# Two batches in flight instead of one: a whole small network woven into two lanes

## The edit

The loops go. Each engine's program is now one straight stream, merged from two lanes. A lane owns two batches, 4 PSUM banks, and its own working tiles and semaphores; it runs both front stages, then all layers of its first batch, then all layers of its second. Every piece of a stage is a generator that yields a planned time before each group of instructions; `woven` merges the two lanes' groups on each engine by these times, when the program is built. On the chip the order is then fixed. The second lane begins 100 us later in the plan.

To fit half the memory, stages change too. Scan steps work on two halves of 372 columns in single PSUM banks, where a step had 744 columns in two. The attention scores of the layers f0 and f1 come from float32 operands in strips of 32 rows, one per head, where three bf16 parts were stacked to 96 rows; minus the row maximum is added to the queries and takes a column of the product, where rows were placed by DMA. Norms take the inverse root on POOL by a power, where ACT took a square root and DVE a reciprocal.

```diff
+LASTS = dict(s0=96.5, x0=14.0, f0=141.5, m0=47.0, a1=38.8, b1=23.0, f1=53.0, m1=61.0, a2=52.0, f2=138.0, s3=81.0, t3=82.0, f3=50.0)
+FRONT = ("s0", "x0")
+LAYERS = ("f0", "m0", "a1", "b1", "f1", "m1", "a2", "f2", "s3", "t3", "f3")
+LANES = 2
+PLAN = [[(n, 2 * k + i) for names in (FRONT, LAYERS) for i in range(2) for n in names] for k in range(LANES)]
+BEGIN = (0.0, 100.0)
+def woven(*programs):
+    ahead = {k: next(p) for k, p in enumerate(programs)}
+    while ahead:
+        k = min(ahead, key=lambda i: (ahead[i], i))
+        at = next(programs[k], None)
+        if at is None:
+            del ahead[k]
+        else:
+            assert at >= ahead[k] - 1e-6, (k, at, ahead[k])
+            ahead[k] = at
...
+            def enter(e, i):
+                now[0] = i
+                if i >= 2:
+                    e.wait_ge(go, i - 1)
+                    e.drain()
+            def leave(e, i):
+                e.drain().then_inc(arrive[i % 2], 1)
+            def singles(lo, hi):
+                return [PS[:, 4 * lk + i, :] for i in range(lo, hi)]
...
-                pe.wait_ge(S(f"{tag}_parts"), s + 1)
-                for n in range(NH):
...
-                        for i in range(3):
-                            ins = pe.matmul(ps[32 * i:32 * i + 32, c, 0:CH], identb[:, 32 * n:32 * n + 32],
-                                            strips(s)[i][:, cols(c)], start=True, stop=True)
...
-                                ins = pe.matmul(ps[0:P0, m, 0:wd], Q6[0:96, e * NH + n, tcols(i)],
-                                                K6[0:96, n, kc * CH:kc * CH + wd], start=True, stop=True)
+                                r = slice(32 * (2 * p + m), 32 * (2 * p + m) + 32)
+                                ins = pe.matmul(ps[0:P0, m, 0:wd], QF[e][r, tcols(i)],
+                                                KF[r, kc * CH:kc * CH + wd], start=True, stop=True)
...
+            def pool_norm(pool, n, tag):
+                pool.wait_ge(S(tag + "_var"), 1)
+                pool.tensor_tensor(st_rstd[:, 0:n], st_var[:, 0:n], minus_half[:, 0:n], ALU.pow).then_inc(S(tag + "_rstd"), 1)
...
-                dve.tensor_tensor(ps, ps, A0["Bm"][:, :], ALU.mult)
...
-                dve.tensor_tensor_scan(RS[k % 2][:, :], RA[k % 2][:, :], ps, 0.0, ALU.mult,
-                                       ALU.add).then_inc(S("a0_scanned"), 1)
+                for u in range(32):
+                    yield u0(u)
+                    k, c = divmod(u, 2)
...
+                    dve.tensor_tensor(ps[:, 0:CH], ps[:, 0:CH], A0["Bm"][:, cols(c)], ALU.mult)
...
+                    dve.tensor_tensor_scan(RS0[k % 3][:, cols(c)], RA0[k % 2][:, cols(c)], ps[:, 0:CH],
+                                           RS0[k % 3][:, CH - 1:CH] if c else 0.0, ALU.mult,
+                                           ALU.add).then_inc(S("a0_scanned"), 1)
...
+            def program(e, layers):
+                for i, (n, b) in enumerate(plan):
+                    yield starts[i]
+                    enter(e, i)
+                    yield from layers[n](e, b)
+                    leave(e, i)
...
-            with pe.Fori(0, NIT) as it:
-                ffn0_pe(pe)
-                attn1_pe(pe)
-                part_over(pe, it + (NIT + 1))
...
+            woven(*(z["pe"](pe) for z in lanes))
```

More of the change, by code:

```diff
@@ L193, in audio_tower @@
[L193 to L202, removed]
@@ L270, in tcols, with tok, twice @@
             return slice(t * P0, (t + 1) * P0)
[L274 to L279, removed]
+        def tok(ps, n):
+            return ps[0:P0, 0:TB * n].rearrange("p (t n) -> p t n", n=n)
+        def twice(z):
+            return z[:, :, :].rearrange("p t (two f) -> p t two f", two=2)
@@ L350, in act_empty @@
-        def act_empty(act, A, dst, rows, func=ACT.Identity, scale=1.0, bias=0.0, signal=None):
-            for c in range(NC):
-                ps, w = A.get()
-                act.wait_ge(A.full, w)
-                act.activation(dst[0:rows, cols(c)], ps[0:rows, 0:CH], func, scale=scale, bias=bias).then_inc(A.free, 1)
-            if signal:
-                act.drain().then_inc(S(signal), 1)
-        def pe_tokens(pe, A, terms, n):
-            for b in range(NB):
+                dve.tensor_reduce(s, sqv, AX.X, ALU.add)
@@ new lines, in pe_turn, with pe_project @@
+            def pe_turn(pe, A, src, f, ready):
+                if ready:
+                    pe.wait_ge(S(ready), 1)
+                for c in range(NC):
+                    ps, w = A.put()
+                    if w > 0:
+                        pe.wait_ge(A.free, w)
+                    for k in range(CT):
+                        ins = pe.transpose(ps[0:f, tcols(k)], src[:, c * CT + k, 0:f], P("ident")[0:P0, 0:P0])
+                    ins.then_inc(A.full, 1)
+            def pe_project(pe, A, weights, src, rows):
+                for c in range(NC):
+                    ps, w = A.put()
+                    if w > 0:
+                        pe.wait_ge(A.free, w)
+                    pe.matmul(ps[0:rows, 0:CH], weights, src[:, cols(c)], start=True, stop=True).then_inc(A.full, 1)
@@ L362, in pe_tokens, with act_empty @@
+            def act_empty(act, A, dst, rows, func=ACT.Identity, scale=1.0, bias=0.0, signal=None):
+                for c in range(NC):
+                    ps, w = A.get()
+                    act.wait_ge(A.full, w)
+                    act.activation(dst[0:rows, cols(c)], ps[0:rows, 0:CH], func, scale=scale, bias=bias).then_inc(A.free, 1)
+                if signal:
+                    act.drain().then_inc(S(signal), 1)
+            def pe_tokens(pe, A, terms, n):
                 ps, w = A.put()
@@ L448, in conv_pair, with pe_back @@
-        def conv_pair(copy, k):
-            d = PAIRS[k][1]
-            copy(xP[k][0:D, :], xT[0:D, 0:XW])
-            copy(xP[k][D:2 * D, :], xT[D:2 * D, d:d + XW])
-        def conv_act(act):
-            A = chan("conv_turned", None)
-            for c in range(NC):
+            def pe_back(pe, A, src, rows, n, ready):
+                pe.wait_ge(S(ready), 1)
+                ps, w = A.put()
+                if w > 0:
+                    pe.wait_ge(A.free, w)
+                for j in range(TB):
+                    ins = pe.transpose(ps[0:P0, j * n:(j + 1) * n], src[0:rows, tcols(j)], P("ident")[0:rows, 0:rows])
+                ins.then_inc(A.full, 1)
@@ L457, in conv_act, with s0_act @@
+            def s0_act(act, b):
+                yield at(1)
+                A = chan("conv_turned", None)
+                for c in range(NC):
+                    ps, w = A.get()
+                    act.wait_ge(A.full, w)
+                    act.activation(xT[:, cols(c)], ps[:, 0:CH], ACT.Identity).then_inc(A.free, 1)
+                yield at(2)
                 ps, w = A.get()
                 act.wait_ge(A.full, w)
-                act.activation(xT[:, cols(c)], ps[:, 0:CH], ACT.Identity).then_inc(A.free, 1)
@@ new lines, in s0_act, with x0_act, s0_dve @@
+                act.wait_ge(S("a0_dt"), 1)
+                for k in range(16):
+                    yield u0(2 * k - 2)
+                    if k >= 2:
+                        act.wait_ge(S("a0_scanned"), 2 * k - 2)
+                    act.activation(RA0[k % 2], A0["dt"], ACT.Exp, scale=nA0[:, k:k + 1]).then_inc(S("a0_decay"), 1)
+            def x0_act(act, b):
+                yield at(9)
+                act_empty(act, chan("sx_turned", None), t(0), D, signal="sx_xT")
+            def s0_dve(dve, b):
+                yield at(0)
+                dve.memset(xT[:, LX:], 0.0)
+                dve.drain().then_inc(S("conv_padded"), 1)
+                yield at(4)
+                dve.wait_ge(S("conv_xT"), 1)
+                for k in range(1, len(PAIRS)):
+                    conv_pair(dve.tensor_copy, k)
+                dve.drain().then_inc(S("conv_pairs"), 1)
+                yield at(17)
+                Y = chan("conv_out", None)
@@ new lines, in s0_pool, with x0_pool, s0_sp @@
+            def s0_pool(pool, b):
+                yield at(19)
+                pool_norm(pool, T, "a0")
+                for k in range(16):
+                    yield u0(2 * k + 1.8)
+                    pool.wait_ge(S("a0_scanned"), 2 * k + 2)
+                    pool.tensor_tensor(RS0[k % 3], RS0[k % 3], A0["Cm"], ALU.mult).then_inc(S("a0_read"), 1)
+            def x0_pool(pool, b):
+                yield at(6)
+                pool_norm(pool, T, "sx")
+            def s0_sp(sp, b):
+                if b % 2 == 0:
+                    yield at(5)
+                    sp.wait_ge(S("conv_xT"), 1)
+                    conv_loads(sp, b + 1)
@@ L734, in attend_pe @@
+                            if not diag:
+                                ins.then_inc(SA.full, 1)
+                        if diag:
+                            for ps in both:
+                                for m in range(2):
                                     ins = pe.matmul(ps[0:P0, m, wd - P0:wd], identb[0:P0, 0:P0], maskqk[:, :],
```

(229 more changed lines are left out.)

3122 lines of the change are left out of this document (1524 added, 1598 removed).

## The computation

```python
h = dilated_conv(x)                          # 8 taps, K*64 -> 64
h = h + mamba0(layernorm(h))                 # scan over tokens, 128 channels, 16 states
h = h + headwise_attention_ffn(h)            # 4 heads x 4 experts of queries, causal, gate
h = h + linear_attention_mlp(h)              # 8 heads, rank 4, gelu MLP
h = h + rope_attention_moe(h)                # 4 causal heads, then top 2 of 8 experts, silu
h = h + dense_attention(h)                   # one head, 64 wide
h = h + tree_ffn(h)                          # 255 nodes, path weights @ (255 x 4096), then . x
h = h + bidirectional_mamba(h)               # two scans, forward and reversed, 16 states each
h = h + moe(h)                               # top 2 of 8 experts, gelu
```

## The kernel as it stood

| quantity | before |
|---|---|
| median of 3 runs | 3777.55 us (3776.82 to 3783.8) |
| profiled execution, own time | 3781.96 us |
| its span | 3780.1 us |
| mean granted TensorE clock | 0.725 |
| busy: PE, PEld | 2523.7 us (67%), 1433.1 us |
| busy: DVE, ACT, POOL | 2001.9 us (53%), 1181.1 us (31%), 591.2 us (16%) |
| instructions | 33730 |

### One profiled run, no edit

How to read it: one execution, slowest core, us unless ns; L and a number is a source line. 1 busy time by engine, 2 the same in 40 slices (tenths; PEclk the granted TensorE clock), 3 DMA queues, 4 the chain that set the end, 5 groups by cost and what they waited for, 6 DMA issues and landing times.

```text
span 3780.1 us, 33730 instructions
## 1 busy us (share of the span) xinstructions
PE 2523.7 (67%) x11740; PEld 1433.1 (38%) x11740; DVE 2001.9 (53%) x3604; ACT 1181.1 (31%) x1864; POOL 591.2 (16%) x327
## 2 busy tenths in 40 slices
PE   6666567676675685547856775785677665566566
PEld 3333244343343353324434433443443242233324
DVE  5555882363463454523355345435534766757486
ACT  3333214224323333222022102202311534445353
POOL 3222700000000000000400040041004322214032
PEclk9677668567586576567867786786778787768677
DMA  3000000000000000000000000000000000000000
GB/s 119 4 4 0 0 1 1 1 2 1 1 1 1 1 2 1 36 9 1 0 1 1 0 1 1 1 0 1 1 0 0 1 1 2 0 2 0 2 0 2
DMA packets 10997, 19.28 MB, mean 5 GB/s; under 512 B 9449, under 2 KB 9689, under 8 KB 9945
## 3 DMA queue, kind: packets, MB, share of 16 engines
q1 hardware_dynamic: 10840, 17.29, 1.3%
HBM read 16.17 MB, written 0.76 MB: 4 GB/s over the span
## 4 chain that ended last, share of the span: by engine, by line
PE 41%; DVE 32%; DVEq 9%; issue 6%; ACT 6%; DMA 2%; PEldq 2%; PEld 1%; ACTq 1%; SPq 1%; POOL 1%; POOLq 0%; another core or an unknown queue 0%
DVE mx L819 6%; PE psum L348 6%; PE psum L1670 4%; PE psum L1671 4%; DVE SCB L1897 4%; PE psum L367 4%; DVEq L1896 3%; PE psum L761 3%; PE psum L776 3%; PE psum L339 2%; DVEq L580 2%; DVE SCB L581 2%; ACT FB L355 2%; DMA FB<-MR 1%; DVE bn L279 1%
## 5 line engine op out<-in xcount | busy, mean ns | idle before, releaser
L1733 POOL TENSOR_TENSOR FB<-FB 124x2048 f32<-124x2048 f32 (+4 forms) x60 | 111.5, 1859 | 2186.7 <-DVEq L1719 2179.9
L1854 POOL TENSOR_TENSOR SCB<-SCB,FB 128x744 f32<-128x744 f32 x128 | 225.8, 1764 | 592.7 <-DVE SCB L1897 565.5
L348 PE MATMUL psum<-FB,weights 64*128 64x372 f32 (+5 forms) x432 | 261.6, 774 | 62.0 <-ACT FB L1817 23.6
L320 ACT ACT_TABLE_LOAD x120 | 154.0, 1283 | 430.8 <-SPq L2135 426.0
L819 DVE TENSOR_REDUCE mx<-psum 124x2 f32<-124x248 f32 (+2 forms) x360 | 244.2, 754 | 16.3 <-PE psum L734 16.2
L806 ACT ACTIVATE SCB<-psum 124x744 f32<-124x744 f32 x360 | 214.1, 652 | 120.3 <-PE psum L764 104.9
L731 PE MATMUL psum<-FB 96*124 96x124 bf16 (+2 forms) x720 | 198.0, 379 | 39.3 <-DVE mx L819 28.7
L1897 DVE TENSOR_TENSOR_SCAN SCB<-SCB,psum 128x743 f32<-128x743 f32 x128 | 217.8, 1701 | 11.5 <-issue 1.8
L1772 PE MATMUL psum<-Hb,selbn 96*128 96x372 bf16 (+2 forms) x512 | 125.3, 377 | 140.2 <-DVE SCB L1897 118.8
L761 PE MATMUL psum<-FB 99*124 99x372 bf16 x720 | 159.6, 316 | 68.5 <-DMA FB<-MR 64.1
L1781 PE MATMUL psum<-SCB,weights 128*128 128x372 f32 x512 | 194.7, 504 | 15.2 <-POOL SCB L1854 15.2
(11 more groups left out here) (367 smaller groups left out, 4943.1 us busy)
## 6 DMA issues: line engine op xcount, KB each, us to landing
weights<-pack_dram SPq DMA_DIRECT2D x3, 1497.0 KB, 16.7
tree_w<-selectors_dram SPq DMA_DIRECT2D x1, 2048.0 KB, 10.7
tree_w<-w2s_dram SPq DMA_DIRECT2D x1, 2048.0 KB
tree_w<-w2s_dram SPq DMA_DIRECT2D x1, 2032.0 KB
tree_w<-ups_dram SPq DMA_DIRECT2D x1, 1920.0 KB, 9.9
vtok<-x_dram SPq DMA_DIRECT2D x8, 186.0 KB
tree_w<-selectors_dram SPq DMA_DIRECT2D x1, 960.0 KB, 6.3
weights<-pack_dram SPq DMA_DIRECT2D x1, 790.0 KB, 4.3
```

The lines of the kernel that those rows point to most:

```text
L348: pe.matmul(ps[0:rows, 0:CH], weights, src[:, cols(c)], start=True, stop=True).then_inc(A.full, 1)
L1854: pool.tensor_tensor(RC[k % 2], RS[k % 2], CS[k % 2], ALU.mult).then_inc(S(f"a3{dn}_read"), 1)
```

## A guess before measuring

The prediction took DVE as the bound: 1950 us of work plus about 340 us of drains gave about 2290 us; about 100 us for lone-lane ends made 2390 us, rounded to 2400 us, range 2130 to 2760 us.

## On the chip

New time over old: 1.0671, so slower.

The change made the kernel slower: 4031.74 us median of 4 runs (4027.45 to 4041.6) against 3778.72 us, a ratio of 1.0671 with a 95% interval of 1.0648 to 1.0694. The profiled execution has a span of 4027.9 us and a mean granted clock of 0.703 (before 3780.1 us and 0.725).

What follows compares the result with a forecast made beforehand.

Steps and rivals of the forecast that it cites:

- the second lane fills idle time: Whole kernel: one batch's dependences bound it, no engine is full; a second lane fills idle stretches, moving the bound to the fuller engine.
- the score products were counted as even: Attention scores: the four heads' float32 products in separate row strips cost the same as the bf16 stacks they replace.
- The sum: Whole kernel: DVE work 1950 us, drains about 340 us, lone-lane ends about 100 us, giving 2390 us, rounded to 2400 us.
- case for a slower kernel: Woven lanes: fixed order stalls both, half the PSUM buffers hide nothing, lanes take turns; about 3850 us, slower given 0.04.
- the clock: PE: busier with two lanes, so nearer 2.4 GHz more often than the mean granted clock of 0.725.
- the bound: Whole kernel: DVE bounds at about 2290 us with drains; PE comes second, close behind.
- 340 us of drains: DVE's queue, 9% of the chain: DVE runs in order, so waiting for one lane's drain blocks the other; about 340 us stays.
- about 1830 us: PE: its 2524 us of busy time at mean clock 0.725, scaled to full clock.
- DVE's own work: DVE: 2002 us busy before; strip splitting goes, halved scan steps add some fixed cost; estimated 1950 us in all.

## Review

### Why the prediction was wrong

The prediction was 2400 us, and the kernel takes 4032 us. That the second lane fills idle time was right, but the gain was sized too large; what the prediction left out or counted as even was larger than that gain.

**The main cause.** The stages that were rewritten so that two lanes fit are 1044 us slower on their own, and weaving them gives back 794 us; the difference is the slowdown of about 250 us. With the lanes one after the other, the same instructions took 4826 us, against 3779 us before the change and 4032 us woven. Most of the 1044 us lies in the headwise attention: its two passes over one batch took about 300 us in turn where they took 120 us before, some 180 us for each of four batches. The rotary attention took 75 us where it took 34 to 36 in three of the four batches. The two last scans with the experts behind them took 277 us where they took 212 us; that this part comes from their halved steps is argued, no run tried it.

**The step that failed first: the score products were counted as even.** The sum took the float32 scores in strips of 32 rows for no dearer than the bf16 products they replace. They are dearer: the two groups of products are 716 us of TensorE's busy time after the change and 358 us before. With bf16 products of 96 rows in their place, the woven kernel took 3658 us, 374 us less, and the kernel with lanes in turn 404 us less. Bf16 products that kept the 32-row strips gave 319 us of the 374, so most of it is float32. All these runs also left out the splitting and stacking that exact bf16 scores need, so going back would give less than that.

**The second: half of PSUM had no price in the sum.** It stood in the prediction only as a remark in its case for a slower kernel. Giving the kernel before only a lane's banks in its two causal attentions, with nothing else of the change but its order there and exponentials by head, made it 351 us slower; giving the lanes in turn all eight banks in those attentions made them 395 us faster. A product needs a free slot of PSUM, and the slot is freed by VectorE's maximum or ScalarE's exponential, so with half of the slots TensorE waits more often. The waits themselves are the smaller part of the price. In the kernel before with half of the banks, the same 11740 matmuls kept TensorE busy 313 us longer, at a mean clock of 0.661 instead of 0.725, and it was idle only 35 us longer.

**The third: the clock.** The prediction let the clock rise because TensorE would be busier. TensorE is busier, 77% of the span against 67%, and the mean granted clock fell from 0.725 to 0.703. In the attention stretch it was busy 569 of 670 us at 0.61. In the second pass of the headwise attention, which makes the scores for the exponentials, busy time and clock went together like this: in the kernel before, 57 of 60 us busy with wide bf16 products at 0.95; with the same products and half of the slots, 97 of 115 us at 0.53; with lanes in turn, float32 strips and all slots, 114 of 125 us at 0.50. With float32 strips and all slots the first pass, which makes the scores for the row maxima, was busy 61 of 70 us at 0.70, and with half of the slots 93 of 117 us at 0.50. So neither the busy share nor the form of the products alone told the clock here. The Trainium skill, "TensorE: Matmul & The Clock Gate", section "Part 1: The HAM clock gate (the “warmup” mystery)", puts the granted clock down to how busy the engine has recently been; the stretch of 114 busy us in 125 at 0.50 doesn't bear that out if busy is read as the profile's busy time. What kept the clock down in that stretch was not separated.

**The fourth: the bound.** The sum took DVE as the bound, 1950 us of work and 340 us of drains, and put TensorE behind it with about 1830 us, its old busy time scaled to the full clock. DVE's own work was sized well (1872 us), but it is not the bound: TensorE is, at 3110 us busy, and 59% of the chain that ended last is its work. The weave gave 794 of 4826 us, 16%, where the forecast was 36% of the kernel before. In the headwise attention there is little left to fill: with one lane alone TensorE was already busy 252 of 301 us.

**The counter-case had the size but not the mechanism.** The prediction's case for a slower kernel put the lanes' taking turns at about 3850 us. Lanes in turn really take 4826 us, so the woven lanes do overlap; the time is long because the stages are.

### What to carry to other kernels

Before two copies of a pipeline are interleaved, price the single copy in the form it must take to fit: run it alone with half of the banks and the new instruction forms. Where a product's slots are emptied by another engine, the number of slots sets how often TensorE waits, and in three of four passes compared here the granted clock went with it (bf16 products: 0.71 to 0.50 and 0.95 to 0.53; float32 strips: 0.70 to 0.50, and 0.50 either way); half of the slots cost 9% without any other change to the products. A busy share below 100% is no proof of room to fill: TensorE's 67% became 77% after the change, and the kernel was slower.

### What the runs showed of the hardware

- Granted clock and busy time can part: 0.50 with TensorE busy 114 of 125 us where the score products were float32 with 32 rows, 0.95 with 57 of 60 us where they were bf16 with 99 rows; the masks and the products with the values had the same form in both. Yet float32 strips of 32 rows also ran at 0.70 to 0.84, in the first passes with all of PSUM.
- Half of the PSUM slots, in the kernel before, left TensorE idle 35 us more and busy 313 us more for the same 11740 matmuls.
- The float32 score products of two heads, strips of 32 rows and 372 columns, four instructions, took 1.60 us in the second pass of the lanes in turn at a clock of 0.50; a wide bf16 product of 372 columns followed the one before by 0.21 us with its mask product between them in the kernel before, where the clock was 0.95.
- The straight program, with no loops left, moved 2.36 MB on the two instruction queues against 1.99 MB, for 36819 instructions executed against 33730. The time for which the profile shows no cause ("issue") was 5% of the chain that ended last, where it was 6%, so the missing loops don't show as a cost.
